# AdaLN block with windowed attention: key and query weights moved behind x and the modulation on one DMA queue, first softmax work moved ahead of the batch loop

### What is the reference?

```python
mod = (silu(c) @ wmod).reshape(8, 6, 1, -1)
sa, ca, ga, sb, cb, gb = (mod[:, i] for i in range(6))   # ga, gb: magnitude at least 0.25
h = layernorm(x) * (1 + ca) + sa
x = x + ga * attention(h)
h = layernorm(x) * (1 + cb) + sb
x = x + gb * ffn(h)

# attention(h), 16 heads of 16: q, k, v = h @ W + b
# token 0 attends to all 1024 tokens (global token)
# 8 windows of 64 tokens, 128 apart, each attend to themselves; all other tokens get 0
# softmax(q @ k.T / 4) @ v, then @ Wo + bo
# ffn(h): gelu(h @ bw1.T + b1) @ bw2.T + b2, with bw = mean(|w|, axis=1) * sign(w)
```

### What was edited?

The loads of `wk` and `wq` leave ScalarE's queue and stand on SyncE's, behind the first half of x, the first part of `wmod` and `ident`, and ahead of the second half of x. ScalarE waits for them and rounds them before it issues the loads of `w_v`, `w_kt`, `w_o`, `bias_v` and `bias_o`; before, it issued these first. VectorE normalises the first half of x ahead of the low part of the key weights. For batch 0 alone, `exponentials(0, 0)`, `scores(0, 1)`, `shift_scores(0, 1)` and `invert_sums(0, 0)` move from iteration 0 into the prologue. The counts of VectorE's own steps follow (22 before the loop and 9 in iteration 0, from 20 and 11).

```diff
--- before.py
+++ after.py
@@ -25,7 +25,7 @@
 SLOTS = 4
 SCALE = float(D) ** -0.5
 EPS = 1e-5
-DVE_BEFORE, DVE_FIRST, DVE_STEPS = 20, 11, 12
+DVE_BEFORE, DVE_FIRST, DVE_STEPS = 22, 9, 12
 F_FIRST, F_STEPS = 4, 6
 SA, CA, SB, CB = range(4)
 WK, WQ, WV = range(3)
@@ -476,6 +476,8 @@
             wmod_cols = wmod.rearrange("(c p) n -> p c n", p=P)
             sp.dma_start(wmod_sb[:, :, 0:2 * E], wmod_cols[:, :, 0:2 * E]).then_inc(mod_loaded, 16)
             sp.dma_start(ident[:], ident_in).then_inc(ident_loaded, 16)
+            for dst, src in ((w_k, wk), (w_q[:], wq)):
+                sp.dma_start(dst, src.rearrange("(c p) n -> p c n", p=P)).then_inc(qk_loaded, 16)
             load_x_ln(0, 1)
             sp.dma_start(g_x[:], x[:, 0, :]).then_inc(g_x_loaded, 16)
             sp.dma_start(wmod_sb[:, :, 2 * E:6 * E], wmod_cols[:, :, 2 * E:6 * E]).then_inc(mod_rest_loaded, 16)
@@ -851,8 +853,8 @@
                 project_v(b, 1)
                 if isinstance(b, int) and b == 0:
                     global_hop_back(0)
-                scores(b, 1)
                 if prev:
+                    scores(b, 1)
                     turn_inverse(b - 1, 1)
                     mix(b - 1, 1, 1 - par)
 
@@ -1029,6 +1031,7 @@
             taken("X10", 0)
             taken("X11", 0)
             global_scores(0, 0)
+            scores(0, 1)
             modulations(((SB, 3), (CB, 4)), mod_rest_loaded, mod_rest_full)
             gate_products()
             batches(pe, iteration)
@@ -1153,7 +1156,8 @@
                 if prev:
                     copy_turned(b - 1, 3)
                 take_values(b, par, 0)
-                exponentials(b, 0)
+                if prev:
+                    exponentials(b, 0)
                 take_values(b, par, 1)
                 global_exp(b, par)
                 if prev:
@@ -1246,12 +1250,13 @@
                         modulate_unit(v + 1, 1 - par, f - 3)
 
             act.dma_start(c_t[:], ct.rearrange("(c p) b -> p c b", p=P)).then_inc(c_loaded, 16)
-            for dst, src in ((w_k, wk), (w_q[:], wq)):
-                act.dma_start(dst, src.rearrange("(c p) n -> p c n", p=P)).then_inc(qk_loaded, 16)
             act.wait_ge(c_loaded, 16)
             nc.scalar.activation(c_e[:], c_t[:], ACT.Exp, scale=-1.0).then_inc(silu_exp, 1)
             for dst, src in ((hmask[:], hmask_in), (bias_q[:], bq), (bias_k[:], bk)):
                 act.dma_start(dst, src).then_inc(small_loaded, 16)
+            act.wait_ge(qk_loaded, 16 * 2)
+            round_weights(WK, w_k)
+            round_weights(WQ, w_q[:])
             for dst, src in (
                 (w_v[:], wv.rearrange("(c p) n -> p c n", p=P)),
                 (w_kt[:], wkt.rearrange("(c p) n -> p c n", p=P)),
@@ -1260,9 +1265,6 @@
                 (bias_o[:], bo.rearrange("(a n) -> a n", a=1).broadcast_to([P, E])),
             ):
                 act.dma_start(dst, src).then_inc(setup_loaded, 16)
-            act.wait_ge(qk_loaded, 16 * 2)
-            round_weights(WK, w_k)
-            round_weights(WQ, w_q[:])
             modulate(0, 0, 0, 0)
             modulate(0, 0, 0, 1)
             act.wait_ge(masks_ready, 1)
@@ -1273,6 +1275,7 @@
             take_queries(0, 0)
             take_keys(0, 1)
             take_queries(0, 1)
+            exponentials(0, 0)
             modulate(0, 0, 1, 0)
             modulate(0, 0, 1, 1)
             take_global_scores(0, 0)
@@ -1565,10 +1568,10 @@
                 normalise(b + 1, 1 - par, 1)
                 pick_modulation(b + 1, 1 - par)
                 pick_keys(b + 1, 1 - par)
-                invert_sums(b, 0)
-
-                shift_scores(b, 1)
                 if prev:
+                    invert_sums(b, 0)
+
+                    shift_scores(b, 1)
                     take_context(b - 1, 1 - par, 1)
                 take_turn(b, par)
                 if after:
@@ -1747,8 +1750,8 @@
             dve.wait_ge(dve_step, step())
             nc.vector.tensor_tensor(c_s[:], c_e[:], c_t[:], ALU.mult).then_inc(silu_ready, 1)
             statistics(0, 0)
+            normalise(0, 0, 0)
             low_parts(WK, w_k)
-            normalise(0, 0, 0)
             low_parts(WQ, w_q[:]).then_inc(weights_ready, 1)
             dve.wait_ge(small_loaded, 16 * 3)
             dve.wait_ge(ident_loaded, 16)
@@ -1785,6 +1788,7 @@
             pick_keys(0, 0)
             statistics(1, 0)
             global_max(0)
+            shift_scores(0, 1)
             dve.wait_ge(mod_rest_full, 1)
             nc.vector.tensor_copy(flat[:, SB, :], mods[:, SB, :])
             nc.vector.tensor_scalar_add(flat[:, CB, :], mods[:, CB, :], 1.0)
@@ -1799,6 +1803,7 @@
                                            ALU.mult).then_inc(gates_ready, 1)
             global_top(0)
             statistics(1, 1)
+            invert_sums(0, 0)
             assert steps["at"] == DVE_BEFORE, steps
             batches(dve, iteration)
             last_batch()
```

### What did one profiled run look like?

One profiled execution on the slowest core, in us unless ns is written; L12 is line 12 of the kernel. 1 busy time (PEld: TensorE's weight loads), 2 busy tenths in 40 slices (PEclk: granted clock), 3 DMA queues, 4 the chain that ended last, 5 costly groups with the idle time before them and its releaser, 6 DMA issues.

```text
span 556.3 us, 14084 instructions
## 1 busy us (share of the span) xinstructions
PE 513.2 (92%) x5104; PEld 436.4 (78%) x5104; DVE 438.4 (79%) x1051; ACT 376.3 (68%) x596; POOL 290.2 (52%) x268
## 2 busy tenths in 40 slices
PE   2796999899999997999896999999999999999997
PEld 2674787778778786877684789999998989999896
DVE  4669598959979898978896587788788888887862
ACT  1455796847878786888666466767776666766750
POOL 3104242664454455463455556766676666766743
PEclk9997999979999999999998899999999999999999
DMA  8633076442708071261513312122221122122112
GB/s 215 163 75 88 2 240 199 118 122 50 187 3 225 9 196 42 78 162 31 134 31 113 86 38 86 62 74 85 85 85 61 61 85 85 60 73 86 39 39 76
DMA packets 52198, 52.14 MB, mean 94 GB/s; under 512 B 3608, under 2 KB 51376, under 8 KB 52152
## 3 DMA queue, kind: packets, MB, share of 16 engines
q1 hardware_dynamic: 49800, 50.06, 31.3%
q10 hardware_dynamic: 2352, 1.47, 1.2%
HBM read 34.72 MB, written 16.79 MB: 93 GB/s over the span
## 4 chain that ended last, share of the span: by engine, by line
PE 58%; DVE 19%; issue 8%; DMA 7%; POOL 3%; ACT 3%; SPq 2%; DVEq 0%; POOLq 0%; ACTq 0%
PE bank L948 16%; PE bank L976 16%; DVE row_max L1304 4%; PE bank L684 3%; PE bank L634 3%; DVE row_sum L1319 3%; DMA x_pair<-x_between 2%; PE bank L574 2%; DVE prob L1310 2%; PE bank L576 2%; PE bank L575 2%; PE bank L927 2%; PE bank L648 2%; DVE x_n L1355 2%; DMA raw<-in_wmod 1%
## 5 line engine op out<-in xcount | busy, mean ns | idle before, releaser
L976 PE MATMUL bank<-signs,act_hi 128*128 128x256 f32 x512 | 121.0, 278 | 1.5 <-DVE attn_tmp L1694 1.1
L1234 ACT ACTIVATE bank<-bank,ffn_small 128x512 f32<-128x512 f32 x128 | 95.3, 754 | 37.5 <-PE bank L948 37.5
L976 PE MATMUL bank<-signs,act_lo 128*128 128x256 f32 x512 | 120.6, 278 | 0.0
L1686 DVE TENSOR_TENSOR act_lo<-bank,act_hi 128x512 fp32r<-128x512 f32 x128 | 86.8, 689 | 30.5 <-ACT bank L1234 28.4
L976 PEld LDWEIGHTS bank<-signs,act_hi 128*128 128x128 f32 x512 | 96.3, 188 | 4.7 <-DVE act_lo L1686 2.1
L976 PEld LDWEIGHTS bank<-signs,act_lo 128*128 128x128 f32 x512 | 96.3, 188 | 2.5
L1232 ACT ACTIVATE act_hi<-bank,ffn_small 128x512 fp32r<-128x512 f32 x68 | 53.3, 784 | 42.5 <-PE bank L948 42.5
L1949 POOL TENSOR_TENSOR y<-y,y_tmp 128x256 f32<-128x256 f32 x64 | 47.4, 740 | 30.7 <-DVE y_tmp L1705 30.2
L1684 DVE CAST act_hi<-bank 128x512 fp32r<-128x512 f32 x60 | 40.9, 682 | 22.0 <-ACT bank L1234 22.0
L1319 DVE TENSOR_REDUCE row_sum<-prob 128x16 f32<-128x1024 f32 x32 | 38.8, 1213 | 18.9 <-ACT prob L1105 18.7
L948 PE MATMUL bank<-h_hi,signs 128*128 128x512 f32 x128 | 52.6, 411 | 0.0
(11 more groups left out here) (195 smaller groups left out, 1253.0 us busy)
## 6 DMA issues: line engine op xcount, KB each, us to landing
x_pair<-x_between SPq DMA_DIRECT2D x16, 512.0 KB, 3.9
out<-y SPq DMA_DIRECT2D x15, 512.0 KB, 3.0
x_pair<-in_x SPq DMA_DIRECT2D x24, 256.0 KB, 4.0
x_win<-in_x SPq DMA_DIRECT2D x16, 256.0 KB, 4.2
x_between<-x_win SPq DMA_DIRECT2D x16, 256.0 KB
x_rest<-in_x SPq DMA_DIRECT2D x8, 256.0 KB
x_between<-x_rest SPq DMA_DIRECT2D x8, 256.0 KB
f_gate_now<-gates_between SPq DMA_DIRECT2D x16, 128.0 KB, 3.7
```

Source lines behind the costliest of these rows:

```text
L976: done = nc.tensor.matmul(result[t % 2][:, 0:E], a[par][:, f, t * P:(t + 1) * P], w2_sign[:, f, :], start=f == 0 and a is act_hi, stop=f = ...
L1234: nc.scalar.activation(bank, bank, ACT.Gelu, scale=alpha1[:, f:f + 1], bias=bias1[:, f:f + 1]).then_inc(gelu_done, 1)
L1686: nc.vector.tensor_tensor(act_lo[par][:, f, :], bank, act_hi[par][:, f, :].bitcast(F32), ALU.subtract).then_inc(act_lo_ready, 1)
```

### What were the times without the change?

| | |
|---|---|
| median of 3 runs | 557.1 us (552.07 to 560.32) |
| profiled execution | 558.3 us, span 556.3 us, mean granted clock 0.981 |
| PE busy | 513.2 us, 92% |
| DVE busy | 438.4 us, 79% |
| ACT busy | 376.3 us, 68% |
| POOL busy | 290.2 us, 52% |
| DMA moved | 52.14 MB, mean 94 GB/s |

### Did it help?

Change in run time: -0.62%.

The changed kernel takes 555.24 us (median of 20 runs, 548.09 to 558.03) and the kernel before 557.6 us (median of 20, 552.07 to 560.32). The ratio is 0.9938, 95% interval 0.9911 to 0.9965: 0.6% faster, 3.5 us of 557.6, between 2.0 and 5.0. It leaves out as slow the runs that lie more than 1.5% above the fastest of their kernel, which are five of the changed kernel's 20 and none of the kernel before; over all runs the medians are 2.4 us apart. A second timing, 12 runs of the changed kernel against 23 of the kernel before, gave 0.9937 (0.9904 to 0.9969). The profiled execution of the changed kernel took 557.19 us, 2 us above its own median. Its span, 555.2 us, is therefore only 1.1 us shorter than the 556.3 of before. It is read here for where things happen, and the gain is taken from the ratio.

A forecast was written before the change was run, and what follows sets the result against it. It took the first 60 us as bound by latencies in turn, DMA first, then VectorE's chain in iteration 0. 557.1 - 1.7 - 3 = 552.4 us; it predicted 552.5, 8 times in 10 between 547 and 557.5.

The forecast's parts named there:

- 1.7 for the earlier loads: Start of the kernel: key and query weights queued ahead of the other weights gain 1.5 to 2 us, entered as 1.7.
- 3 for the softmax work moved ahead of the loop: Iteration 0: moving the second scores' shift up keeps some 3 us of TensorE's 5 us standstill.
- TensorE's wait for the second shifted scores: Iteration 0: TensorE stands still 5.01 us until the shift at 49.6 us; the third scores need no longer wait.
- the early steps: Start: TensorE begins near 7 us, key and query weights land near 9, the first modulation begins near 13.
- five DMA issues between the rounding and the modulation: ScalarE at the start: five issues of about 0.5 us each precede the first modulation, putting it near 13 us.
- the forecast's own case for a slowdown: Start and iteration 0: weights near 11 us, modulation no earlier, gates' 1.1 us eats the gain, or batches absorb it: 558.5 us.
- the second group's exponential stayed where it was: Iteration 0: the second group's probabilities still come after ScalarE's modulation of batch 1, so only some 3 of 5 us are kept.
- charged the gate products 1.1 us: Iteration 0: the gate products come 1.1 us later behind the moved scores.
- the hole that was named for it: VectorE in iteration 0: the moved shift (1.22 + 1.29 us) runs in holes around the gates, one of 1.57 us.
- The batches follow at their own pace: The loop: both gains come before it, so they should reach the end whole, giving 552.4 us.

### Why was the prediction right in its result and wrong in steps?

The forecast was 552.5 us with a range of 547 to 557.5, from a sum of 4.7 us off 557.1: 1.7 for the earlier loads and 3 for the softmax work moved ahead of the loop. Measured were 555.24 us and a ratio of 0.9938 [0.9911, 0.9965], 3.5 us off 557.6. Direction and size hold. Both terms came out below their forecast, but neither by more than the noise, and the sum of 4.7 us lies inside the measured 2.0 to 5.0. What the traces contradict are steps of the reasoning: what the first modulation waits for, how much the gate products are delayed, and that the clock was put at nothing.

**The main cause.** By the point values most of the gain comes from the softmax work of batch 0 that stands in front of the loop. With that part alone the kernel measured 0.9956 [0.9921, 0.9991], 2.5 us, and batch 1 began 2.4 us earlier in its profile. With the loads alone it measured 0.9978 and 0.9983 in two timings, about 1 us, each with an interval that holds 1. The product of the two parts, 0.9934, agrees with the whole, 0.9938. Behind it stands TensorE's wait for the second shifted scores, 5.01 us long before and gone after: the third scores start at 46.67 us instead of 49.75, and with the moved softmax work alone at 47.85.

**The loads: forecast 1.5 to 2 us, about 1 us measured.** In the profile of the changed kernel the early steps came as forecast: TensorE started at 7.65 us (forecast near 7), the query weights landed near 10 (forecast 9), ScalarE's first modulation of x began at 12.94 us (forecast near 13), 1.85 us earlier. But the reason given for 13 us, five DMA issues between the rounding and the modulation, did not set it. ScalarE issued them beside its two roundings, from 10.09 to 12.60 us, and then still waited for VectorE's `mod_now`, 0.3 us longer. The roundings took 1.15 us together and 1.1 in the kernel before, not the 1.3 of the forecast. The chain of waits of the changed kernel runs from the query weights through VectorE (start us, us, what):

```profile
3.86 6.21 DMA w_q<-in_wq
...
10.08 0.63 ACT w_hi L1216
...
10.73 0.56 DVE w_lo L1634
11.34 0.69 DVE w_lo L1634
...
12.67 0.18 DVE mod_now L1364
```

The modulation vectors, which TensorE had finished at 11.2 us, stood behind the low parts of weights that now landed 1.7 us later than before (the rounding starts at 10.08 for 8.38 us). The wait for `wmod` had become a wait for `w_q`. And the transfers vary: in one execution with this queue order `w_q` landed 8.5 us after its issue instead of 6.2, and the modulation began at 15.18 us, 0.39 us later than in the kernel before. That is the forecast's own case for a slowdown (weights late, modulation where it was or later), and it came in one of six profiles.

So one pair of profiles overstates the lead. The six profiles with the new order of the loads began the modulation at 13.57 us in the mean, the two with the old order (14.79 and 14.17) at 14.48: 0.9 us, not 1.85. The first scores came at 24.92 and 25.77 us in the mean, again 0.9 us apart, and about 1 us is what was timed. With so few profiles this is no more than the agreement of three numbers, but it puts the shortfall in the size of the lead, and leaves open whether the forecast's 1.7 us is wrong at all, as the timed intervals reach 3.2 and 2.8 us.

In the one pair the lead shrank on its way, from 1.85 us at the modulation to 1.16 at the first scores (24.76 for 25.92), but nothing shows that the change did this. The first key and query products run slowly in every profile, one matmul of 512 columns every 0.43 us and later every 0.23. In the changed kernel, at either pace:

```profile
21.00 0.63 PE L577 MATMUL bank<-h_lo,w_hi 128*128 128x512 f32 x1
21.43 0.63 PE L578 MATMUL bank<-h_hi,w_lo 128*128 128x512 f32 x1
...
22.93 0.40 PE L578 MATMUL bank<-h_hi,w_lo 128*128 128x512 f32 x1
23.17 0.40 PE L576 MATMUL bank<-h_hi,w_hi 128*128 128x512 f32 x1
```

Nine ran at the slow pace before and twelve in both profiles of the changed kernel; three more cost 3 x (0.43 - 0.23) = 0.6 us, which is most of the 0.69 us lost. But the number does not belong to the order of the loads: with the moved softmax work alone, loads as before, it was twelve, with the loads alone twelve and eight in two profiles of one kernel, and in the two other kernels with the new order seven and nine. The Trainium skill, page "TensorE: Matmul & The Clock Gate", section "Part 1: The HAM clock gate", says that the number of slow matmuls at the start varies from run to run of one kernel; the twelve and eight agree.

**The scores: forecast 3 us, about 2.5 us measured, between 0.5 and 4.4.** The wait of 5.01 us went, as forecast, and the second group's exponential stayed where it was (49.90 for 49.64 us), as forecast too, since it stands behind the modulation of batch 1. The step that failed is the price. The forecast charged the gate products 1.1 us, for standing behind the moved scores, and nothing for the clock. They did begin 1.03 us later against the block ahead of them (3.91 us after the global scores' start instead of 2.88), but in the changed kernel's two profiles they also ran at half the granted clock and took 3.21 and 3.58 us instead of 1.89, 1.3 to 1.7 us more. Nor did the shift shorten the hole that was named for it in these two: VectorE's wait for the gate products was 1.57 us and became 2.22 and 2.59, and only a smaller hole of 0.93 us earlier was filled. Where the clock did not fall, in the changed kernel with batch 2's x loaded earlier, the gate products took 1.89 us and the wait was 0.90, so there some 0.7 us of that hole were filled. With the moved scores put one block further ahead, into a gap of 1.3 us in which TensorE waited for ScalarE, and with falls of the clock at like places, `gate_sign` (VectorE's first step behind the gate products), the second exponential of batch 0 and the first of batch 1 all came 1.27 us earlier than in the changed kernel, 0.18 us of which were there at the first scores. In this pair of profiles that shows the gates on the chain, and some 1.1 us given away in the order of two blocks of matmuls.

**"The batches follow at their own pace": true where the clock is the same, and yet the lead seen in two profiles can mislead.** From the first exponential of batch 1 to the second of batch 2 the changed kernel is 2.05 us ahead throughout. Then the lead jumps to 5.44, goes back to 4.2 and ends at 1.7, each time where TensorE's granted clock falls to half in one of the two profiles and not in the other. Two profiles of the changed kernel began batch 1 at 72.00 and 70.45 us.

**How much of the gain is clock.** For 148 timed runs of these kernels the mean granted clock is on record. A straight-line fit with one slope for all and a level for each kernel gives 4.5 us less for each 0.01 more clock, with 1.3 us of scatter. Runs of the kernel before had 0.979 in the mean and the changed kernel's 0.983, which makes 2.0 us; at equal clock the two differ by 1.4 us. So more than half of the gain goes along with fewer or shorter falls. That the change causes this, by taking away the 5 us of idle time ahead of the fall at 50 us, is argued and not shown: the changed kernel has falls of its own at 36 us and later, and no experiment held the clock. By the same fit the kernel with the moved scores one block further ahead, whose clock was 0.980, lies 3.5 us below the kernel before at equal clock, and the one with batch 2's x loaded earlier 1.2 us. What this fit leaves to the order of the work is larger where the scores fill TensorE's gap, and the earlier load of x adds nothing to it that the fit can see. It is a fit, and no run that held the clock bears it out.

### What carries over to other kernels?

When loads are reordered, follow the lead past the first instruction that starts earlier: ask which load now lands last, and whether what waits for it stands ahead of something that was ready on the same in-order engine. Work moved forward into a hole has two prices, its own engine's and that of the chain behind it on the other engine; here a hole of 1.3 us in TensorE's work, one block further ahead, held the same matmuls and delayed the gate products by 0.2 us instead of 1.03, counted from the first scores. And a gain below 1% can't be read from one pair of profiles: here the same order of loads began the modulation anywhere from 12.72 to 15.18 us. Markers through the whole span (the same instruction in each batch, side by side) show which part of a difference belongs to the changed code.

### What did the runs show of the hardware?

TensorE's granted clock fell to half (1.2 GHz) in the middle of work that kept it busy by the profile (from 37.5 to 39.0 us of the changed kernel it was busy all 1.50 us, at 0.50). In seven of eight profiles this came once or twice before batch 1; in the one of the changed kernel with batch 2's x loaded earlier it did not fall there at all, with the same order of work up to 36 us as the changed kernel. Ahead of the fall near 36 us TensorE was not idle, it ran the modulation products of 8 columns and the gate products; ahead of the one at 50 us in the kernel before it had stood idle for 5 us. Before batch 1 a fall lasted 3.5 to 7 us, and the eight gate products, where one stood over them, took 3.2 to 3.6 us instead of 1.89. Further, from 16.6 to 21.4 us of the changed kernel TensorE ran one 512-column matmul every 0.43 us, later one every 0.23, while the profile's granted clock read 1.00 throughout, so at the start that column did not show the slow pace. And one and the same 256 KB load, `w_q` on SyncE's queue behind x, `wmod`, `ident` and `wk`, took 5.9 to 8.5 us from issue to landing in six profiles.
